# A selective-scan feed-forward stage: one scan product in place of three, with the order of its products and helpers changed

## The chip, the cores and the metric

The kernel runs on one core of a Trainium2 chip. The metric is the device time of one launch in microseconds; the time before is the median of three runs, 1899.39 us (1897.98 to 1899.96). A core has five engines that run their own instruction queues in order and meet through semaphores: TensorE (PE, matrix products into PSUM), VectorE (DVE), ScalarE (ACT), GpSimd (POOL, which here works on SBUF alone) and SyncE (SP).

## The reference, cut to what matters

`x` has 64 batches of 128 tokens and 128 features. Four blocks follow one another, each added to `x`: an attention layer, the feed-forward part that is changed here, a second attention layer, and a mixture of experts. The feed-forward part turns each batch's tokens into 64 slices by a softmax, runs a two-way selective scan ("hydra") over the 64 slices, and spreads the result back to the tokens:

```python
sw = softmax((xm @ W_slice.T + b_slice) / temp)                 # per token and head, over 64 slices
st = einsum('bhnc,bhng->bhgc', fx, sw) / (snorm + 1e-05)        # slices, 512 features
z, xBC, dt = split(st @ in_w.T)                                 # 512, 640, 16 columns
dt = softplus(dt + dt_bias)
x, B, C = split(silu(conv3(xBC)))                               # 512, 64, 64
y = scan_forward(x, dt, B, C) + scan_backward(x, dt, B, C)      # 8 heads, state 64, each shifted by one
y = y + x * repeat(x @ fcD_w.T + Dp, 64)                        # the skip term
yg = rmsnorm(y * silu(z)) * norm_w
out = einsum('bhgc,bhng->bhnc', yg @ out_w.T, sw) @ out_w2.T + out_b
```

## The kernel before, in words

All of it is in `ffn0`. The 64 batches go in eight groups of eight (`GB = 8`), so that one group has N = 512 slice columns. A group has two halves. The *front* half (softmax over slices, and the slices) of group g + 1 is cut into 39 pieces, `front(g + 1, k)`, and each engine's queue has these pieces laid between the steps of the *back* half of group g by hand: each call of `point()` emits the next piece. Piece k belongs to token batch j = k // 4; phase 0 transposes the normalized x (L824) and the softmax weights (L837), phase 1 makes the logits (L829 to L831) and transposes the slices (L847), phase 2 transposes the maximum nm (L843), phase 3 adds it (L852) and makes the slices of the batch before (L860 to L862). GpSimd's share is two products: sw = E * rZ in phase 0 (L1241), and the low half of sw in phase 1 (L1247), which L860 waits for. The last group has no front to carry.

The back half on TensorE: the slices by W_fx (L894), then nine chunks of 128 rows of the input product (L905, each 4 x 3 matmuls of high and low halves, L879 to L881) in the order z (chunks 0 to 3), x (4 to 7), B and C (8), into four PSUM banks in turn; then dt (L913, the same lines with 16 columns), the fcD product over the four x chunks (L921) into 8 rows, and B times C (L928). ScalarE and VectorE gate each z chunk (L1364, L1105) and do the three-tap convolution and silu of each x and B/C chunk (L1374, L1112 to L1117, L1383, L1123, L1128). VectorE makes the masked B-C products CBl and CBu (L1164, L1166).

Then the scan, in four pairs of batches (`NT = 4`). The scan is a product with a 64 x 64 matrix per head: decay between two slices times C.B, lower triangle forward and upper backward. For one pair t: GpSimd lays out the decays (`ranges`, L1230, two operations), TensorE sums them (L943, L945), ScalarE takes the exponent (Dec, L1404); TensorE transposes x (L950); VectorE makes three weighted copies of x (XX, L1177: by the skip factor xd, by forward dt, by backward dt) and Wl = Dec * CBl (L1180); GpSimd makes Wu = Dec * CBu (L1269). TensorE adds the skip copy through the identity (L961, 8 products of 64 rows) and both directions (L975, 32 products of 64 x 64). An f32 product leaves two records in the trace. VectorE multiplies by the gate (L1188), ScalarE makes the high half and the square (L1410, L1411), GpSimd the low half and the partial sums (`low`, L1287 to L1294); the low half of the last pair is VectorE's (L1193). TensorE makes the out product (L998) and goes on to the tokens (L1012, L1021 to L1028).

What waits for what around the scan is written out as semaphore waits: L975 waits for XX, Wl and Wu; `ranges` of pair t + 1 waits until L945 of pair t has read Rf, which has one buffer. Each pair on TensorE is: decays, transposes, one piece of the front, skip, both directions, three pieces of the front.

```python
for i, s in ((2, xd[:, t * 8:t * 8 + 8]), (0, v[:, t * 16:t * 16 + 8]),
             (1, v[:, t * 16 + 8:t * 16 + 16])):
    dve.tensor_tensor(XX[:, i, :]..., x3, s.unsqueeze(2).broadcast_to([P, 8, 64]), ALU.mult).then_inc(s_XX, 1)
```

## Time and profile before

| what | value |
|---|---|
| median of 3 runs | 1899.39 us |
| the profiled execution's own time | 1902.14 us |
| its span, first to last instruction | 1900.3 us |
| mean granted TensorE clock | 0.859 of full |
| instructions | 43767 |
| busy: PE / DVE / ACT / POOL | 1378.7 / 1122.9 / 879.3 / 820.9 us |

The page gives each engine's busy time over the whole span. The span covers four blocks of different character, so the stretches of the feed-forward groups have to be read by themselves: by windows cut at the first instruction of each group (L894), by the groups of instructions with what ended the idle time ahead of them, and by the timeline of single pairs. A busy time joins overlapping records of an engine; pipelined products overlap in it. Clock 1.0 is 2.4 GHz, 0.5 is 1.2 GHz.

### The profile page before, as it was taken

How to read it: one execution, taken by the hardware profiler on the slowest of the kernel's cores; microseconds unless marked ns; L12 is line 12 of the kernel's file. 1: busy time of each engine (PE TensorE's matmuls, PEld its weight loads, DVE VectorE, ACT ScalarE, POOL GpSimd, SP SyncE). 2: the span in 40 equal slices, each digit the busy share in tenths (PEclk: the TensorE clock that was granted, in tenths of full speed). 3: DMA queues.
4: the chain of work that ended last, by engine and by line, in shares of the span. 5: the costliest groups of instructions: out<-in, count | busy, mean ns of one | idle time of the engine just before them, and what ended most of it. 6: DMA issues, size and time to landing. Idle time of an engine off the chain costs nothing. (4 is left out here: it accounts for less than half of the span.)

```text
span 1900.3 us, 43767 instructions
## 1 busy us (share of the span) xinstructions
PE 1378.7 (73%) x14812; PEld 987.8 (52%) x14886; DVE 1122.9 (59%) x2714; ACT 879.3 (46%) x1861; POOL 820.9 (43%) x924
## 2 busy tenths in 40 slices
PE   3578836989899898998989989757940001999980
PEld 3467624455564555645556455436840001999970
DVE  6478845565756657565575665446863110777764
ACT  2467725454554545444454453225731111776650
POOL 0288813160431605225052160412705775677770
PEclk9699957899999999998999999787555555999995
DMA  4390020000000000000000000020001112444438
GB/s 120 45 156 3 0 101 1 1 2 2 1 2 1 2 1 1 2 1 2 1 2 2 1 2 1 1 105 7 1 0 38 52 54 68 133 137 139 138 101 265
DMA packets 105978, 80.28 MB, mean 42 GB/s; under 512 B 11036, under 2 KB 100648, under 8 KB 105206
## 3 DMA queue, kind: packets, MB, share of 16 engines
q1 hardware_dynamic: 88694, 57.37, 12.5%
q0 software_dynamic: 8704, 16.93, 2.5%
q10 hardware_dynamic: 8448, 4.20, 0.7%
q8 instruction: 85, 1.39, 0.3%
q14 instruction: 47, 0.39, 0.1%
HBM read 33.62 MB, written 31.74 MB: 34 GB/s over the span
## 5 line engine op out<-in xcount | busy, mean ns | idle before, releaser
L1241 POOL TENSOR_TENSOR t_b_sw<-t_b_E,t_b_rZ 128x512 f32<-128x512 f32 x64 | 66.7, 1042 | 398.0 <-DVE t_b_rZ L1064 396.6
L2004 POOL DMA_INDIRECT moe_outs<-t_f_yo,t_f_XR x144 | 173.4, 1204 | 78.2 <-issue 56.6
L1913 PE MATMUL PS<-t_IDB,t_f_XR 128*128 128x128 bf16 x288 | 28.2, 221 | 184.4 <-DMA t_f_XR<-moe_rows 183.7
L1851 POOL DMA_INDIRECT moe_rows<-t_d_XR,t_d_pos x128 | 122.8, 959 | 75.3 <-issue 40.3
L1928 PE MATMUL PS<-t_f_xT,t_d_wall 128*128 128x256 bf16 x432 | 118.8, 275 | 1.9 <-issue 1.8
L1247 POOL TENSOR_TENSOR t_b_swb<-t_b_sw,t_b_swb 128x512 bf16<-128x512 f32 x64 | 73.8, 1153 | 104.3 <-ACT t_b_swb L1326 103.2
L1929 PE MATMUL PS<-t_f_xT,t_d_wall 128*128 128x256 bf16 x432 | 118.4, 274 | 0.0
L1930 PE MATMUL PS<-t_f_xT,t_d_wall 128*128 128x256 bf16 x432 | 118.3, 274 | 0.0
L1913 PEld LDWEIGHTS PS<-t_IDB,t_f_XR 128*128 128x128 bf16 x288 | 19.4, 99 | 185.6 <-DMA t_f_XR<-moe_rows 185.6
L881 PE MATMUL PS<-t_b_sth,t_b_winl 128*128 128x512 bf16 x287 | 108.8, 379 | 0.8
L879 PE MATMUL PS<-t_b_sth,t_b_winh 128*128 128x512 bf16 x287 | 109.0, 380 | 0.1
L880 PE MATMUL PS<-t_b_stl,t_b_winh 128*128 128x512 bf16 x273 | 103.5, 379 | 0.2 <-issue 0.2
L1977 DVE TENSOR_TENSOR t_f_hf<-t_f_sg,PS 128x512 f32<-128x512 f32 x72 | 49.5, 688 | 74.4 <-ACT t_f_sg L1960 71.6
L583 ACT ACTIVATE t_a_PT<-PS,t_a_ncf 128x128 f32<-128x128 f32 x256 | 72.9, 369 | 40.7 <-PE PS L500 40.7
L486 POOL TENSOR_TENSOR t_a_PT<-t_a_PT,t_a_MT 128x512 f32<-128x512 f32 x64 | 81.2, 1268 | 5.9 <-ACT t_a_PT L583 5.0
L1213 DVE SCALAR_TENSOR_TENSOR t_b_UU<-PS,t_b_R,t_b_UU 128x512 bf16<-128x512 f32 x64 | 48.0, 749 | 53.6 <-ACT t_b_UU L1430 53.5
L544 DVE SCALAR_TENSOR_TENSOR t_a_PT<-PS,t_a_cf,t_a_MT 128x128 f32<-128x128 f32 x256 | 72.0, 344 | 12.0 <-issue 5.8
L1944 PE MATMUL PS<-t_f_wt,t_f_hh 128*128 128x128 bf16 x432 | 76.1, 219 | 2.7 <-DVE t_f_yo L1993 2.6
L511 PE MATMUL PS<-t_a_PT,t_a_VX 128*32 128x128 f32 x1024 | 58.1, 282 | 27.2 <-issue 24.6
L1945 PE MATMUL PS<-t_f_wt,t_f_hh 128*128 128x128 bf16 x432 | 76.1, 219 | 0.0
L1946 PE MATMUL PS<-t_f_wt,t_f_hl 128*128 128x128 bf16 x432 | 76.1, 219 | 0.0
L1987 DVE TENSOR_TENSOR t_f_hl<-t_f_hf,t_f_hh 128x768 bf16<-128x768 f32 x72 | 69.0, 958 | 10.1
(385 smaller groups left out, 4683.5 us busy)
## 6 DMA issues: line engine op xcount, KB each, us to landing
t_f_wt<-t_d_wall SPq DMA_DIRECT2D x72, 192.0 KB
moe_rows<-t_a_fill SPq DMA_DIRECT2D x1, 9360.0 KB, 68.8
t_f_XR<-moe_rows SPq DMA_DIRECT2D x72, 130.0 KB
t_g_y<-moe_outs SPq DMA_DIRECT2D x32, 256.0 KB, 6.0
t_X<-in_x SPq DMA_DIRECT2D x8, 512.0 KB, 7.4
out_x<-t_X ACTq DMA_DIRECT2D x16, 256.0 KB, 6.0
t_d_w<-in_dw SPq DMA_DIRECT2D x1, 3072.0 KB, 14.3
t_b_WinT<-in_bWin SPq DMA_DIRECT2D x1, 2336.0 KB, 8.8
```

Source lines behind the costliest of these rows:

```text
L486: pool.tensor_tensor(pt, pt, MT[:, :].unsqueeze(1).broadcast_to([P, HS, P]), ALU.mult).then_inc(s_pa, 1)
L879: pe.matmul(o, wh_(k), xh_(k), start=(k == 0), stop=False)
L880: pe.matmul(o, wh_(k), xl_(k), start=False, stop=False)
L881: last = pe.matmul(o, wl_(k), xh_(k), start=False, stop=(k == n - 1))
L1851: pool.indirect_dma_start(XS, bass.IndirectOffsetOnAxis(pos[:, k, b:b + 1], 0), XR[:, r, k, j, :], None).then_inc(s_sc[r], 16)
L1928: pe.matmul(o, wall[:, wh], xh, start=True, stop=False)
L1929: pe.matmul(o, wall[:, wh], xl, start=False, stop=False)
L1930: last = pe.matmul(o, wall[:, wl], xh, start=False, stop=True)
L1944: pe.matmul(o, hh[:, p, q], wt[:, r % WD, 0, wc], start=(k == 0), stop=False)
L1945: pe.matmul(o, hh[:, p, q], wt[:, r % WD, 1, wc], start=False, stop=False)
L1946: last = pe.matmul(o, hl[:, p, q], wt[:, r % WD, 0, wc], start=False, stop=(k == 2))
L2004: pool.indirect_dma_start(YS, bass.IndirectOffsetOnAxis(XR[:, r, j, P:P + 1].bitcast(I32), 0), yo[:, r, j, :], None, bounds_check=2 * C["B ...
```

## The change

The scan matrix is now built before the decay is known. Per pair, GpSimd makes Gm = dt_f * CBl + dt_b * CBu (`scans`: two spreads and a sum) for all four pairs while the chunks run, and later Gt = xd * identity (`skip`). VectorE adds that diagonal (Gm + Gt) and multiplies by Dec (`weigh`). TensorE then needs one product per head and half (16 a pair instead of 8 + 32) with plain x, which ScalarE copies from PSUM (`decay`). To have its operands early the order of the products is changed: dt first, then B/C and x chunks (8, 4, 5, 6, 7), then z, into three banks, with bank 0 for the small ones. The fcD product goes to four column tiles of 32 (one per x chunk) whose sum is taken by the product with S8 that replaces the transposes of L936. Rf, XX and W have two buffers, and the steps and pieces of the front are laid out anew on all four engines.

Lines of the diff that only rename or repeat are left out, as are most removed lines, which stand in the listing above; indentation is cut. Setup and host side:

```diff
+    GS = 4
...
 def T(name, shape, dt=F32):
...
-fcT = T("fcT", [P, KC * 8])
+fcT = T("fcT", [P, KC * 32])
+S8 = T("S8", [P, 8])
+IDM = T("IDM", [P, G])
...
 def _(dve):
+    for r in range(2):
+        q = slice(64 * r, 64 * r + 64)
+        dve.tensor_copy(IDM[q, :], IDF[q, 64 * r:64 * r + 64])
+    dve.tensor_tensor(S8[:, :], IDF[:, 0:8], IDF[:, 32:40], ALU.add)
+    dve.drain()
+    for k in range(2, KC):
+        dve.tensor_tensor(S8[:, :], S8[:, :], IDF[:, 32 * k:32 * k + 8], ALU.add)
+        dve.drain()
...
+xdh = T("xdh", [P, N])
+Rf = T("Rf", [P, 2, 2, N])
...
-Wl = T("Wl", [P, N])
-Wu = T("Wu", [P, N])
-XX = T("XX", [P, 3, N])
+Gm = T("Gm", [P, GS, N])
+Gt = T("Gt", [P, 2, N])
+W = T("W", [P, 2, N])
+XX = T("XX", [P, 2, N])
...
+CONV = (8, 4, 5, 6, 7)
+BANK = {8: 1, 4: 2, 5: 3, 6: 1, 7: 2, 0: 3, 1: 1, 2: 2, 3: 3}
...
+"bWfx": c(a["L0_ffn_W_fx"].T), "bWo2": chunked(ow.T), 
+"bfc": chunked(np.pad(a["L0_ffn_hy_fcD_w"].T, ((0, 0), (0, 24)))),
```

TensorE:

```diff
+        def chunk(m, s):
+            split3(PS[:, BANK[m], :], lambda k: winh[:, k, m * P:(m + 1) * P],
...
+                   lambda k: stl[:, k, :], s)
...
         for t in range(NT):
...
+            last = split3(PS[:, 0, t * 16:(t + 1) * 16], lambda k: sth[:, k, q], lambda k: stl[:, k, q],
+                          lambda k: winh[:, k, 1152:1168], lambda k: winl[:, k, 1152:1168], None,
+                          arrive=g * 4 if t == 0 else None)
         last.then_inc(s_dt, 1)
...
+        chunk(8, s_u)
+        chunk(4, s_u)
+        chunk(5, s_u)
+        pe.wait_ge(s_c1, g * 5 + 1)
+        chunk(6, s_u)
+        pe.wait_ge(s_v, g + 1)
+        pe.wait_ge(s_cx, g * 5 + 1)
+        pe.sem_inc(s_null, 1)
+        for j in range(GB):
+            last = pe.matmul(PS[64 * (j % 2):64 * (j % 2) + 64, 0, (j // 2) * G:(j // 2 + 1) * G],
+                             cB[:, 0, j * G:(j + 1) * G], cB[:, 1, j * G:(j + 1) * G], start=True, stop=True)
+        last.then_inc(s_cb, 1)
+        point()
+        pe.wait_ge(s_c1, g * 5 + 2)
+        chunk(7, s_u)
         pe.wait_ge(s_c1, g * 5 + 3)
-            last = pe.matmul(PS[0:8, 2, :], fcT[:, k * 8:(k + 1) * 8], cx[:, k, :],
+        chunk(0, s_z)
+        pe.wait_ge(s_c1, g * 5 + 4)
+        chunk(1, s_z)
+        pe.wait_ge(s_CB, g + 1)
         pe.wait_ge(s_cx, g * 5 + 5)
...
+        for k in range(KC):
+            q = 32 * k
+            last = pe.matmul(PS[q:q + 32, 0, :], fcT[:, q:q + 32], cx[:, k, :], start=True, stop=True,
+                             tile_position=(0, q))
+        last.then_inc(s_xq, 1)
+        point()
+        pe.wait_ge(s_c1, g * 5 + 5)
+        chunk(2, s_z)
         pe.wait_ge(s_xs, g + 1)
...
         for t in range(NT):
+            last = pe.matmul(PS[:, 0, t * 8:(t + 1) * 8], xdh[:, t * P:(t + 1) * P], S8[:, :],
+                             start=True, stop=True)
         last.then_inc(s_xd, 1)
+        point()
+        pe.wait_ge(s_zs, g * 4 + 1)
+        chunk(3, s_z)
+        def ahead(t):
...
             pe.wait_ge(s_Rf, n * 2 + 1)
+            if t == 0:
+                pe.wait_ge(s_xa, g + 1)
+            else:
+                pe.wait_ge(s_Dec, n)
+            pe.matmul(PS[:, 0, :], UF[:, :], Rf[:, t % 2, 0, :], start=True, stop=False)
             pe.wait_ge(s_Rf, n * 2 + 2)
+            pe.matmul(PS[:, 0, :], UB[:, :], Rf[:, t % 2, 1, :], start=False, stop=True).then_inc(s_seg, 1)
+            if t == 0:
+                pe.wait_ge(s_zs, g * 4 + 2)
+            else:
+                pe.wait_ge(s_xc, n)
             for c in range(KC):
...
             last.then_inc(s_xt, 1)
+        def scan(t):
+            n = g * NT + t
...
+                pe.wait_ge(s_zs, g * 4 + 4)
+            else:
+                pe.wait_ge(s_yg, n * 2)
+            pe.wait_ge(s_xc, n + 1)
+            pe.wait_ge(s_W, n + 1)
+            pe.sem_inc(s_null, 1)
             for c in range(KC):
                 for r in range(2):
...
-                    pe.matmul(PS[:, 2 + r, c * G:(c + 1) * G], XX[q, 2, c * P:(c + 1) * P],
-                              IDF[q, 64 * r:64 * r + 64], start=(c == 0), stop=False,
-                            last = pe.matmul(o, XX[q, d, h * 64:(h + 1) * 64], Wd[q, h * G:(h + 1) * G],
-                                             start=False, stop=(d == 1), skip_group_check=True)
+                    for h2 in range(2):
+                        h = 2 * c + h2
+                        o = PS[64 * h2:64 * h2 + 64, 2 + r, c * G:(c + 1) * G]
+                        last = pe.matmul(o, XX[q, t % 2, h * 64:(h + 1) * 64], W[q, t % 2, h * G:(h + 1) * G],
+                                         start=True, stop=True)
+            last.then_inc(s_Y, 1)
+        def points(k):
+            for _ in range(k):
+                point()
+        ahead(0)
+        points(1)
+        ahead(1)
+        points(2)
+        scan(0)
+        points(2)
+        ahead(2)
+        points(2)
+        scan(1)
+        points(2)
+        ahead(3)
+        points(2)
+        scan(2)
+        points(2)
+        scan(3)
+        points(3)
         pe.wait_ge(s_ygl, g * (NT - 1) + NT - 1)
         pe.wait_ge(s_ygd, g + 1)
```

VectorE (`taps`, `silu` and `gate` keep their instructions and take the chunk from CONV and BANK):

```diff
+        wait(dve, s_G, g * NT)
...
+        dve.tensor_tensor(v3, PS[:, 0, 0:NT * 16].rearrange("p (t h) -> p t h", h=16),
...
+        point()
+        point()
+        taps(0)
+        point()
...
+        taps(1)
+        silu(0)
+        point()
+        taps(2)
+        silu(1)
+        point()
+        taps(3)
+        silu(2)
+        point()
...
+        cbp = PS[:, 0, 0:NT * G].rearrange("p (t l) -> p t l", l=G)
...
+        taps(4)
+        silu(3)
+        point()
+        silu(4)
+        gate(0)
+        point()
+        gate(1)
+        point()
+        point()
+        gate(2)
+        point()
+        dve.wait_ge(s_xd, g + 1)
+        dve.tensor_tensor(xd[:, :].rearrange("p (t h) -> p t h", h=8),
+                          PS[:, 0, 0:NT * 8].rearrange("p (t h) -> p t h", h=8),
+                          Dp[:, :].unsqueeze(1).broadcast_to([P, NT, 8]), ALU.add).then_inc(s_xa, 1)
+        point()
+        gate(3)
+        def weigh(t):
...
-            for i, s in ((2, xd[:, t * 8:t * 8 + 8]), (0, v[:, t * 16:t * 16 + 8]),
-                         (1, v[:, t * 16 + 8:t * 16 + 16])):
-                dve.tensor_tensor(XX[:, i, :].rearrange("p (h c) -> p h c", c=64), x3,
+            dve.wait_ge(s_G, n + 1)
+            wait(dve, s_Y, n - 1)
+            dve.tensor_tensor(Gm[:, t % GS, :], Gm[:, t % GS, :], Gt[:, 1, :], ALU.add)
...
-            dve.tensor_tensor(Wl[:, :].rearrange("p (h l) -> p h l", l=G),
-                              CBl[:, t, :].unsqueeze(1).broadcast_to([P, 8, G]), ALU.mult).then_inc(s_W, 1)
+            dve.drain()
+            dve.tensor_tensor(W[:, t % 2, :], Dec[:, :], Gm[:, t % GS, :], ALU.mult).then_inc(s_W, 1)
+        def gated(t):
+            n = g * NT + t
+            dve.wait_ge(s_Y, n + 1)
             for r in range(2):
...
+        point()
+        weigh(0)
+        point()
+        weigh(1)
+        point()
+        point()
+        gated(0)
+        point()
+        point()
+        weigh(2)
+        point()
+        point()
+        gated(1)
+        point()
+        point()
+        weigh(3)
+        point()
+        gated(2)
+        point()
+        point()
+        point()
+        gated(3)
+        point()
+        dve.wait_ge(s_ygh, g * NT + NT)
+        dve.tensor_tensor(pair_cols(ygl, NT - 1), pair_cols(zs, NT - 1), pair_cols(ygh, NT - 1),
+                          ALU.subtract).then_inc(s_ygd, 1)
+        point()
```

GpSimd:

```diff
 def _(pool):
     def ranges(n, t):
-        wait(pool, s_seg, n)
+        wait(pool, s_seg, n - 1)
         for d, M in enumerate((LTM, UTM)):
...
+                Rf[:, t % 2, d, :].rearrange("p (h l) -> p h l", l=G),
...
+    def spread(dst, per_head, per_col):
+        pool.tensor_tensor(dst.rearrange("p (h l) -> p h l", l=G),
+                           per_head.unsqueeze(2).broadcast_to([P, 8, G]),
+                           per_col.unsqueeze(1).broadcast_to([P, 8, G]), ALU.mult)
+    def scans(n, t):
+        wait(pool, s_W, n - GS + 1)
+        spread(Gm[:, t % GS, :], dv[:, 0, t * 16:t * 16 + 8], CBl[:, t, :])
+        spread(Gt[:, 0, :], dv[:, 0, t * 16 + 8:t * 16 + 16], CBu[:, t, :])
+        pool.drain()
+        pool.tensor_tensor(Gm[:, t % GS, :], Gm[:, t % GS, :], Gt[:, 0, :], ALU.add)
+        pool.drain()
+    def skip(n, t):
+        wait(pool, s_W, n)
+        spread(Gt[:, 1, :], xd[:, t * 8:t * 8 + 8], IDM[:, :])
+        pool.drain().then_inc(s_G, 1)
     def front(g, k):
...
+        def points(k):
+            for _ in range(k):
+                point()
+        n = g * NT
+        points(6)
...
-            pool.tensor_tensor(Wu[:, :].rearrange("p (h l) -> p h l", l=G),
-                               CBu[:, t, :].unsqueeze(1).broadcast_to([P, 8, G]), ALU.mult).then_inc(s_Wp, 1)
+        ranges(n, 0)
+        points(2)
+        pool.wait_ge(s_CB, g + 1)
+        scans(n, 0)
+        points(1)
+        ranges(n + 1, 1)
+        points(1)
+        scans(n + 1, 1)
+        points(1)
+        scans(n + 2, 2)
+        points(2)
+        scans(n + 3, 3)
+        points(1)
+        pool.wait_ge(s_xa, g + 1)
+        skip(n, 0)
+        points(1)
+        points(1)
+        ranges(n + 2, 2)
+        skip(n + 1, 1)
+        points(1)
+        skip(n + 2, 2)
+        points(1)
+        ranges(n + 3, 3)
+        points(3)
+        skip(n + 3, 3)
+        points(1)
+        low(n, 0)
+        points(4)
+        low(n + 1, 1)
+        points(3)
+        low(n + 2, 2)
+        points(1)
+        low(n + 3, 3)
```

ScalarE:

```diff
+        def slot(i):
+            if i < 2:
+                wait(act, s_zs, g * 4)
+            elif i < 7:
+                act.wait_ge(s_cx, g * 5 + i - 1)
...
+                act.wait_ge(s_zs, g * 4 + i - 6)
+        def tap(i):
+            m = CONV[i]
+            act.wait_ge(s_u, g * 5 + i + 1)
+            if m < 8:
...
+            act.activation(cx[:, m - 4, :] if m < 8 else Dec[:, :], PS[:, BANK[m], :], ACT.Identity,
+                           bias=cb[:, m - 4:m - 3], scale=cw[:, 3 * m - 10:3 * m - 9]).then_inc(s_c0, 1)
+        def tanh(i):
+            m = CONV[i]
+            act.wait_ge(s_c1, g * 5 + i + 1)
+            slot(i)
+            act.activation(tn[:, i % 2, :], cx[:, m - 4, :] if m < 8 else Dec[:, :],
+                           ACT.Tanh).then_inc(s_tc, 1)
+        def tanh_z(m):
+            act.wait_ge(s_z, g * 4 + m + 1)
+            slot(5 + m)
+            act.activation(tn[:, (5 + m) % 2, :], PS[:, BANK[m], :], ACT.Tanh).then_inc(s_tz, 1)
+        point()
...
+        point()
+        tap(0)
+        point()
+        tap(1)
+        tanh(0)
+        point()
+        tap(2)
+        tanh(1)
+        point()
+        tap(3)
+        tanh(2)
+        point()
+        point()
+        tap(4)
+        tanh(3)
+        point()
+        tanh(4)
+        tanh_z(0)
+        point()
+        tanh_z(1)
+        point()
...
+        act.copy(xdh[:, :], PS[:, 0, :]).then_inc(s_xs, 1)
+        point()
+        tanh_z(2)
+        point()
+        point()
+        tanh_z(3)
+        def decay(t):
...
+            act.wait_ge(s_xt, n + 1)
+            wait(act, s_Y, n - 1)
+            act.copy(XX[:, t % 2, :], PS[:, 1, :]).then_inc(s_xc, 1)
+        def halves(t):
+            n = g * NT + t
...
+        def points(k):
+            for _ in range(k):
...
+        decay(0)
+        points(1)
+        decay(1)
+        points(4)
+        decay(2)
+        points(1)
+        halves(0)
+        points(3)
+        decay(3)
+        points(1)
+        halves(1)
+        points(3)
+        halves(2)
+        points(1)
+        halves(3)
+        points(2)
         for i in range(KC):
```

## Rows read from the trace of the kernel before

**Rows 1.** The page, part 1: busy time of each engine.

```profile
PE 1378.7 (73%) x14812; PEld 987.8 (52%) x14886; DVE 1122.9 (59%) x2714; ACT 879.3 (46%) x1861; POOL 820.9 (43%) x924
```

**Rows 2.** Windows: us, busy PE PEld DVE ACT POOL, clock, DMA; groups 1-8, 7, 5, 8.

```profile
333.20:1264.60 931.40, 834.65 (x8468) 510.11 (x8536) 548.73 (x1111) 436.34 (x791) 304.68 (x296) 0.95 0.01 1
...
1045.60:1161.20 115.60, 104.01 (x1089) 64.34 (x1099) 71.95 (x148) 57.87 (x106) 40.27 (x39) 0.99 0.01 1
...
806.30:926.40 120.10, 108.79 (x1089) 66.56 (x1099) 71.95 (x148) 57.98 (x106) 40.27 (x39) 0.94 0.01 2
...
1161.20:1264.60 103.40, 87.17 (x845) 50.66 (x850) 45.20 (x84) 31.13 (x49) 22.83 (x23) 0.90 0.00 1
```

**Rows 3.** Windows: the scan stage of the third group.

```profile
615.00:655.00 40.00, 33.02 (x479) 23.96 (x483) 30.72 (x59) 20.12 (x40) 30.09 (x30) 0.91 0.01 2
```

**Rows 4.** Waits of TensorE in groups 2 to 7: total, times, longest.

```profile
PE PS L975 <- DVE t_b_Wl L1180: 27.5, 24, 1.4
```

**Rows 5.** Timeline of the third group's first pair: start, duration, engine.

```profile
615.00 0.60 ACT L1404 ACTIVATE t_b_Dec<-PS 128x512 f32<-128x512 f32 x1 [1.02 <-PE PS L945]
...
615.85 0.68 DVE L1177 TENSOR_TENSOR t_b_XX<-PS,t_b_xd 128x512 f32<-128x512 f32 x1
...
616.67 1.11 PE L961 MATMUL PS<-t_IDF,t_b_XX 64*128 64x64 f32 x16
617.16 1.04 POOL L1230 TENSOR_TENSOR t_b_Rf<-t_b_dtA,t_b_LTM 128x512 f32<-128x512 f32 x1
617.64 1.11 DVE L1180 TENSOR_TENSOR t_b_Wl<-t_b_Dec,t_b_CBl 128x512 f32<-128x512 f32 x1
618.16 1.49 POOL L1230 TENSOR_TENSOR t_b_Rf<-t_b_dtA,t_b_UTM 128x512 f32<-128x512 f32 x1
...
618.85 0.34 PE L975 MATMUL PS<-t_b_Wl,t_b_XX 64*64 64x64 f32 x8 [1.07 <-DVE t_b_Wl L1180]
...
619.94 0.22 PE L843 MATMUL PS<-t_IDB,t_b_nm 128*8 128x128 bf16 x1
...
621.85 0.61 PE L837 MATMUL PS<-t_IDB,t_b_swb 128*128 128x128 bf16 x8
```

**Rows 6.** Timeline of TensorE: fcD product, and first product, third group.

```profile
607.59 3.60 PE L921 MATMUL PS<-t_b_cx,t_b_fcT 128*8 128x512 f32 x8
...
570.75 1.94 PE L894 MATMUL PS<-t_b_TT,t_b_WfxT 128*64 128x512 f32 x8 [0.63 <-DVE t_X L1219]
```

**Rows 7.** Groups of instructions, groups 2 to 7: count | busy, mean ns | idle before.

```profile
L1241 POOL TENSOR_TENSOR t_b_sw<-t_b_E,t_b_rZ 128x512 f32<-128x512 f32 x48 | 50.0, 1042 | 310.0 <-DVE t_b_rZ L1064 310.0
L1247 POOL TENSOR_TENSOR t_b_swb<-t_b_sw,t_b_swb 128x512 bf16<-128x512 f32 x48 | 55.3, 1153 | 82.6 <-ACT t_b_swb L1326 81.8
L1287 POOL TENSOR_TENSOR t_b_stl<-t_b_zs,t_b_sth 128x512 bf16<-128x512 f32 x18 | 24.1, 1339 | 0.0
L1292 POOL TENSOR_TENSOR t_b_cx<-t_b_cx 128x256 f32<-128x256 f32 x24 | 17.3, 722 | 0.0
L1269 POOL TENSOR_TENSOR t_b_Wu<-t_b_Dec,t_b_CBu 128x512 f32<-128x512 f32 x24 | 30.6, 1273 | 30.4 <-ACT t_b_Dec L1404 30.4
L1123 DVE SCALAR_TENSOR_TENSOR t_b_cx<-t_b_tn,t_b_cx 128x512 f32<-128x512 f32 x24 | 20.4, 848 | 3.0
L1317 ACT COPY t_b_xnT<-PS 128x256 bf16<-128x256 bf16 x48 | 17.7, 368 | 19.7 <-PE PS L824 19.6
```

**Rows 8.** Timeline: the third group's first chunk product and last stl.

```profile
576.63 0.38 PE L879 MATMUL PS<-t_b_sth,t_b_winh 128*128 128x512 bf16 x1
576.71 0.69 DVE L1095 TENSOR_TENSOR t_b_stl<-PS,t_b_sth 128x512 bf16<-128x512 f32 x1 [0.17 <-ACT t_b_sth L1355]
...
577.28 0.38 PE L879 MATMUL PS<-t_b_sth,t_b_winh 128*128 128x512 bf16 x1
```

**Rows 9.** Last group: the stretch without cover, then the out product's first.

```profile
1189.40:1231.20 41.80, 29.35 (x384) 17.82 (x382) 20.69 (x37) 11.33 (x19) 22.25 (x22) 0.82 0.00 1
...
1231.24 0.63 PE L880 MATMUL PS<-t_b_stl,t_b_whoh 128*128 128x512 bf16 x1 [2.71 <-DVE t_b_stl L1193]
```

175 lines of the change are left out of this document (24 added, 151 removed).

## The prediction, made before the changed kernel was run

> **What bounds it now.** I read the page first, then stretches, then waits and the timeline. TensorE is busy for 1378.7 us of the 1900.3 us span [rows 1], so the question is what it does where the change lies. The change touches the eight group passes of the feed-forward part, 931.4 us from the first one's start to the last one's end [rows 2]. The seven that carry the next group's front half take (931.4 - 103.4) / 7 = 118.3 us each; the last carries none and takes 103.4. In a whole group TensorE is busy for 104.0 to 108.8 us, VectorE for 72.0, ScalarE for 57.9, GpSimd for 40.3: TensorE's own work and the waits in its queue are the length of a group. The reader should see too that groups of the same instructions differ: 115.6 us at a granted clock of 0.99, 120.1 at 0.94 [rows 2]. The clock is at the lower of its levels (1.2 of 2.4 GHz) for part of the scan stage, where TensorE is busy for 33 of 40 us at 0.91 [rows 3].
>
> The largest single wait there is for VectorE's product with the decay: 27.5 us in 24 pairs of six groups, 1.1 us a pair [rows 4]. One pair in order of time shows why [rows 5]: the skip transposes (L961) start at 616.67, their last work ends at 617.78, and the scan product (L975) starts at 618.85, when the product Wl is there. That product took 1.11 us and GpSimd's neighbour 1.49 where the one before it took 1.04; they stand end to end, not side by side.
>
> **What is removed, per whole group.**
> - Skip product and wait: 618.85 - 616.67 = 2.2 us a pair of windows, four pairs, 8.7 us [rows 5]. The diagonal now rides in the weights.
> - Scan product: 64 records a pair become 32. They run from 618.85 to where the next work (L843) starts at 619.94, 1.1 us; half is 0.55, four pairs 2.2 us [rows 5].
> - fcD product: eight records, 3.60 us, one after the other into 8 columns. The first product of a group (L894) has eight records of the same length on 64 columns that alternate between the two halves of the array, in 1.94 us: two of those run side by side [rows 6]. No row has four tiles of 32 columns. The bounds are 3.60 (no overlap) and a quarter, 0.90; I take 0.95, since the nearest row shows the halves overlapping in full. That gives back 2.65 us.
> The sum is 13.5 us. The transposes of xd become products with the same moving width of 8; nothing.
>
> The Trainium skill (TensorEngine Tiling (Array Packing), Available Configurations) has four tiles of 32 columns working at once; by it the fcD product is an estimated 0.9 us. The trace shows this only for two halves.
>
> **What is added.** On ScalarE one copy of x a pair, 0.60 us by the exponent of the same size [rows 5], 2.4 a group in an engine busy for half its time. On VectorE the three products from PSUM (0.68 each [rows 5]) and the product Wl go, two products of whole tiles come, at 0.69 when alone (L1123's shortest form; its mean is 0.85 [rows 7]); about 5 us less a group, and no gain, as it is not the bound. The few setup operations cost at most 1.5 us, once; I count 1 in the last group's round figure.
> On GpSimd Wu goes, 4 x 1.27 = 5.1 us. Each pair gets two spreads at 1.04, a sum at about 1.2 and a spread for the skip at 1.04, so 4 x 4.3 = 17.3. It grows by 12 us, to 52 of some 113: not full by the average. But it works in order, and the front half's sw and its low half (1.04 and 1.15 [rows 7]) stand in the same queue. From the moment CB is there to the last half that the out product needs, I count three ranges pairs (6.2), the scans (13.4), four skips (4.2), six sw and five low halves (12.0) and the yg low halves (5.9: twice 2.4 with the two sums behind them, and one 1.15 [rows 7]), 41.7 us in a stretch that TensorE would leave about 48.
>
> To this comes the collision [rows 5]. Two whole-tile operands of VectorE make GpSimd wait and the other way round. In that stretch VectorE has eight weighing operations and two silu of 0.69, and some ten short ones of the norm: up to 9 us more. So GpSimd and TensorE end up about level, and I laid the queue out pair by pair by these durations. **New waits of TensorE:**
> - Start: dt comes first and wants the fourth stl at once. It ends at 577.40, the first product starts at 576.63 and three quarters of dt's first tile is done in 0.25 [rows 8]: 0.8 with the signal. Nothing else covers it, since the chunks that did now stand behind.
> - Second token's low half behind scans(0), sw and ranges(1), which is 3.4 + 1.04 + 2.1 + 1.15 from CB on, plus collisions: 0.8.
> - Third token's low half behind scans(1), scans(2), sw, scans(3): 2.1.
> - Pair 0 and 1: VectorE does weigh(0) and weigh(1) ahead of the front's Z and maximum; each of them waits for GpSimd (skip(1) waits for W(0), then skip(2) for W(1), and the low half is queued behind): 1.1, 1.1 and 0.7.
> - The copy of x stands ahead of the front's xnT on ScalarE: twice 0.60, then 0.37, and two signals, against two blocks of transposes at 0.6 on TensorE [rows 5, 7]: 0.75, twice where nothing else is late.
> - Sixth token: ScalarE reaches swb and mT late behind halves(1): 1.2.
> - End: gated(3) now stands behind the front's Z chain, but the old tail was as long: 0.3.
> These are 9.6 us; 1.1 of it replaces waits of 0.35 and 0.18 that those places have already. So 13.5 - 8.5 = **5 us net** per whole group, 35 us for seven. The clock I leave where it is: TensorE still stops and goes in the scan stage. If that is wrong it is worth up to 3 us a group either way, about what separates 115.6 at 0.99 from the mean of 118.3 [rows 2].
>
> **Last group.** Here nothing covers the scan stage: from the fcD product to the out product 41.8 us, in which TensorE is busy for 29 at a clock of 0.82 [rows 9]. The order of now runs seg, exponent, weights, product, gate for one pair after another. After: the first chunk product of a group stands 5.9 us after its start (576.63 against 570.75 [rows 6, 8]), so dt ends near 1167. Three records take 0.65 us [rows 8], so chunks 8, 4, 5 and 6 (48 records) end at 1177.5; tap, taps, silu and CB follow in 3.5: 1181. Scans and ranges(1) take GpSimd 15.5 + 1 for collisions, then skip(0) 1.1: 1198.6. From there its queue (two ranges pairs, three skips, a wait for W(1), two yg low halves and the first part of the third) is 15 us. With 2 for signals between engines the out product begins at about 1216 instead of at 1231.2: **15 us** less.
>
> Sum: 35 + 15 = 50. The profiled execution took 1902.1 us (its span and 1.8 around it), so 1852; the median of the three runs is 2.7 lower, and 1902.1 - 50 - 2.7 is 1849.
>
> **The rivals.**
> 1. GpSimd is hidden (24 in 100). My queue assumes most collisions happen; if the front's operations fall into the gaps, only the start's 0.8, xnT's 1.5 and about half of the rest stay, and with fewer gaps the clock holds. Then 11 us a group and 18 in the last, 95: 1805. For it speaks that GpSimd's waits for rZ are 310 us in six groups, slack that it now has [rows 7].
> 2. The 32-column tiles run one after another (10 in 100): 8 x 2.65 = 21 more: 1870.
> 3. The same kind of waits as mine, half as long again, 4 us more a group (10 in 100): 1877.
> 4. **Slower** (14 in 100): GpSimd's queue sets the pace of the pairs. Its place is skip(t), which waits for W(t-1) while sw or the low half of the front stands behind it, and TensorE stops at the front's product with swb. Each pair then pays a full round, which I price as two whole-tile operations of VectorE, each blocked by one of GpSimd's (0.69 + 1.04 twice, less what was counted), some 2.5 us more a pair. It decides from 15.7 us of new waits a group (13.5 removed, and 15 / 7 from the last group); with 8.5 + 10 they are 18.5, so 7 x 5 us slower than no gain, less the last group's 15: 1902 + 35 - 15 - 3 = 1919. Against it: the queue holds 42 us of own work in 48.
> 5. The parts cancel (4 in 100): 1899. That the change doesn't do what it says is in this: the products and the queue order are plain in the diff.
>
> The Trainium skill (SBUF — State Buffer, Who interferes with whom) says that the pair of ports that VectorE and GpSimd share is an exclusive lock, held for a whole instruction, and speaks against moving work to GpSimd. If every one of the 14 whole-tile operations of VectorE in the scan and chunk stages added its full length to the queue, GpSimd would be the bound, and the sum would go to rival 4. The end-to-end rows of the pair agree with the lock; how often it strikes after the change no row shows.
>
> **The numbers.** The forecast itself has 38 in 100, with 1835 to 1865 as its own range (2 us a group either way). The range of 1800 to 1886 holds it and rivals 1 to 3. A measurement of this kernel tells 0.2%, about 4 us, from no change. Faster: 38 + 24 + 10 + 10 = 82 in 100; same 4; slower 14.
>
> **What would show it.** In the profile after: a whole group at 112 to 114 us; the waits for Wl gone from TensorE's list, and in their place waits for swb from GpSimd, for Tn and nm from VectorE and for xnT; the fcD product at about 1 us from first to last start (3.6: rival 2); GpSimd's wait for rZ down from 310 us to under 100, and its busy time up by 12 a group; the out product of the last group at about 50 us after its chunk stage begins. I am wrong if the groups are under 109 us (waits were overcounted), or over 118 with TensorE waiting for GpSimd in each pair.

## The result, and the profile after

The changed kernel takes 1891.34 us (median of 12 runs, 1879.39 to 1901.11); the kernel before, run beside it, 1899.68 (12 runs). The ratio is 0.9949, 95% interval 0.9926 to 0.9973: 0.5% faster, where 2.7% were forecast. The profiled execution took 1893.04 us with a span of 1891.2.

The page of the changed kernel, part 1: TensorE's work fell by 66 us and GpSimd's rose by 110 against [rows 1], with some 2,900 instructions fewer (40894 against 43767).

```profile
PE 1312.6 (69%) x13301; PEld 940.1 (50%) x13382; DVE 1113.3 (59%) x2655; ACT 892.1 (47%) x1893; POOL 931.0 (49%) x1020
```

Windows of the changed kernel: groups 2 to 7, group 2, group 3, group 8; then three stretches of 4 us from the longest wait of group 3 on, two in its scan stage, and from CB to the out product in group 2. The last two run from the out product to the end of the group, in groups 2 and 3. Columns as in [rows 2].

```profile
449.50:1163.50 714.00, 594.32 (x5402) 359.65 (x5463) 426.30 (x835) 356.48 (x660) 323.33 (x306) 0.95 0.01 1
449.50:565.50 116.00, 96.08 (x900) 58.74 (x910) 71.22 (x140) 59.32 (x110) 53.92 (x51) 0.97 0.01 1
565.50:685.80 120.30, 100.67 (x900) 60.69 (x911) 70.93 (x140) 59.44 (x110) 53.91 (x51) 0.93 0.01 1
1163.50:1254.80 91.30, 74.36 (x657) 42.04 (x662) 41.45 (x76) 34.22 (x54) 37.05 (x35) 0.94 0.01 1
585.50:589.50 4.00, 0.26 (x3) 0.14 (x3) 3.76 (x5) 0.37 (x1) 2.26 (x2) 0.81 0.00 0
589.50:593.50 4.00, 4.00 (x33) 2.68 (x33) 3.70 (x7) 2.24 (x5) 0.00 (x0) 0.50 0.02 4
593.50:597.50 4.00, 3.95 (x23) 1.99 (x23) 3.20 (x9) 1.07 (x3) 2.25 (x3) 0.84 0.00 0
625.50:629.50 4.00, 3.23 (x15) 2.13 (x16) 3.10 (x9) 1.53 (x4) 3.83 (x4) 0.50 0.02 4
629.50:633.50 4.00, 3.65 (x17) 1.88 (x15) 1.68 (x3) 1.47 (x4) 0.52 (x2) 0.65 0.01 2
478.60:531.60 53.00, 41.83 (x399) 25.09 (x403) 39.60 (x74) 30.51 (x62) 43.94 (x41) 1.00 0.01 1
...
531.60:565.50 33.90, 31.26 (x346) 22.47 (x347) 13.20 (x35) 13.98 (x23) 5.34 (x7) 1.00 0.01 1
650.20:685.80 35.60, 32.95 (x346) 22.90 (x348) 13.20 (x35) 13.98 (x23) 5.34 (x7) 0.95 0.01 2
```

To be seen here. First, **the whole gain lies in the last group**: 91.3 us against 103.4 [rows 2], 12.1 less. Groups 2 to 7 take 714.0 / 6 = 119.0 each, and the seven whole groups, from 332.9 to 1163.5, 118.7; before they took 118.3. Second, the work did go: TensorE is busy for 594.3 / 6 = 99.1 us a group where it was 106.7 (640.0 us in 709.3 before), and idle for 19.9 where it was 11.6. Third, whole groups have the same instructions and different lengths: groups 1 and 2 take 116.6 and 116.0 us, the five others 118.3 to 120.3. In all seven TensorE's clock falls to the lower level (1.2 of 2.4 GHz) behind the longest wait, in group 3 behind a stretch in which TensorE was busy for 0.26 us of 4; it stays there for some 7 us (3 to 3.5 in groups 4 and 5). The five longer ones have the lower level again in the scan stage, where TensorE stops and goes (group 1 too, for 3.5 us). Behind the out product the lengths are two: 33.9 us at full clock, and 35.6 in the four groups in which 3 to 3.5 us there are at the lower level.

Waits of TensorE in groups 2 to 7: total, times, longest.

```profile
PE PS L857 <- DVE t_b_nm L1128: 34.8, 18, 4.1
PE PS L874 <- POOL t_b_swb L1351: 17.1, 24, 1.5
PE PS L844 <- ACT t_b_xnT L1437: 16.1, 22, 1.3
PE PS L866 <- ACT t_b_mT L1453: 14.3, 18, 0.9
PE PS L838 <- DVE t_b_xhl L1099: 7.2, 6, 1.2
PE PS L893 <- DVE t_b_stl L1279: 6.8, 6, 1.2
...
PE PS L893 <- DVE t_b_stl L1145: 2.7, 6, 0.5
```

The 27.5 us for Wl [rows 4] are gone. In their place stand 34.8 for nm, 17.1 for swb, 16.1 for xnT and 14.3 for mT (mT is the one of the four that was in the list of before, with 10.0). The first is 5.8 us a group and has a single wait of 4.1 in it. The timeline of the third group shows that wait and what leads to it:

```profile
573.83 1.28 ACT L1510 ACT_TABLE_LOAD   x1
...
575.43 1.28 ACT L1512 ACT_TABLE_LOAD   x1
...
577.00 1.28 ACT L1457 ACT_TABLE_LOAD   x1
...
578.29 0.60 ACT L1457 ACTIVATE t_b_E<-PS 128x512 f32<-128x512 f32 x1
...
578.79 0.77 ACT L1494 ACTIVATE t_b_Dec<-PS,t_b_cb,t_b_cw 128x512 f32<-128x512 f32 x1
...
579.59 0.74 DVE L1164 SCALAR_TENSOR_TENSOR t_b_Dec<-PS,t_b_cw,t_b_Dec 128x504 f32<-128x504 f32 x1 [5.20 <-ACT t_b_Dec L1494]
...
585.27 1.04 POOL L1316 TENSOR_TENSOR t_b_Rf<-t_b_dtA,t_b_LTM 128x512 f32<-128x512 f32 x1
585.30 3.00 DVE L1180 SCALAR_TENSOR_TENSOR t_b_cB<-t_b_tn,t_b_Dec 64x512 f32<-64x512 f32 x2
586.27 1.49 POOL L1316 TENSOR_TENSOR t_b_Rf<-t_b_dtA,t_b_UTM 128x512 f32<-128x512 f32 x1
588.50 0.69 DVE L1128 TENSOR_REDUCE t_b_nm<-PS 128x8 bf16<-128x512 f32 x1 [0.19 <-issue]
...
589.24 0.27 PE L857 MATMUL PS<-t_IDB,t_b_nm 128*8 128x128 bf16 x1 [4.07 <-DVE t_b_nm L1128]
```

dt is now the first product, so ScalarE meets the softplus ahead of the first tap: three table loads of 1.28 us, one each for its exponent, its logarithm and, behind them, E of the front. The first tap starts at 578.79, VectorE has by then waited 5.20 us for it, and everything behind it is late: silu(0) (3.00 us, beside GpSimd's two ranges of 1.04 and 1.49), then the maximum nm, for which TensorE waits 4.07 us.

GpSimd in group 2, from CB on (CBu is VectorE's product that ends CB), and the start of the out product; GpSimd's operations between the last two of its rows are left out.

```profile
478.59 0.41 DVE L1217 TENSOR_TENSOR t_b_CBu<-PS,t_b_UTM 128x252 f32<-128x252 f32 x1
...
479.11 1.04 POOL L1322 TENSOR_TENSOR t_b_Gm<-t_b_dv,t_b_CBl 128x512 f32<-128x512 f32 x1 [7.35 <-DVEq L1219]
...
486.22 1.61 POOL L1351 TENSOR_TENSOR t_b_swb<-t_b_sw,t_b_swb 128x512 bf16<-128x512 f32 x1
...
502.15 1.50 POOL L1316 TENSOR_TENSOR t_b_Rf<-t_b_dtA,t_b_LTM 128x512 f32<-128x512 f32 x1 [0.18 <-issue]
...
508.39 1.04 POOL L1322 TENSOR_TENSOR t_b_Gt<-t_b_xd,t_b_IDM 128x512 f32<-128x512 f32 x1 [0.63 <-DVE t_b_W L1246]
...
531.60 0.38 PE L893 MATMUL PS<-t_b_sth,t_b_whoh 128*128 128x512 bf16 x1 [1.24 <-DVE t_b_stl L1279]
```

Waits of GpSimd in the same stretch:

```profile
POOL t_b_swb L1351 <- ACT t_b_swb L1446: 4.3, 2, 3.1
POOL t_b_Gt L1322 <- DVE t_b_W L1246: 2.0, 2, 1.4
```

From 479.11 to 507.8 GpSimd has no wait of over 0.24 us: ranges, scans, skips, and between them the front's sw and its low half, for which TensorE waits (L874). From CBu to the out product are 53.0 us, of which GpSimd is busy for 43.9. In group 1 and the five longer groups, where the clock falls in the scan stage, it is 54.6 to 55.6 us with the same work of GpSimd.

The sizes of the steps, in the timeline and the groups of instructions (groups 2 to 7):

```profile
603.04 1.07 PE L955 MATMUL PS<-t_b_cx,t_b_fcT 128*32 128x512 f32 x8
...
622.87 0.69 PE L1008 MATMUL PS<-t_b_W,t_b_XX 64*64 64x64 f32 x32
...
L1351 POOL TENSOR_TENSOR t_b_swb<-t_b_sw,t_b_swb 128x512 bf16<-128x512 f32 x48 | 58.2, 1212 | 85.1 <-ACT t_b_swb L1446 82.2 <-issue 2.9
L1345 POOL TENSOR_TENSOR t_b_sw<-t_b_E,t_b_rZ 128x512 f32<-128x512 f32 x48 | 52.4, 1091 | 232.6 <-DVE t_b_rZ L1114 228.8 <-issue 3.9
...
L1331 POOL TENSOR_TENSOR t_b_Gm<-t_b_Gm,t_b_Gt 128x512 f32<-128x512 f32 x24 | 30.4, 1268 | 3.4
...
1221.78 0.63 PE L894 MATMUL PS<-t_b_stl,t_b_whoh 128*128 128x512 bf16 x1 [4.07 <-POOL t_b_stl L1407]
```

### The profile page after: what moved, and what is told of

It is laid out like the page before. It is cut to its first block and busy times, and to the rows that moved or that the text cites. A ratio compares the mean times of both kernels' runs of the same rounds, so it can differ in the third digit from the quotient of the medians.

```text
span 1891.2 us, 40894 instructions
## 1 busy us (share of the span) xinstructions
PE 1312.6 (69%) x13301; PEld 940.1 (50%) x13382; DVE 1113.3 (59%) x2655; ACT 892.1 (47%) x1893; POOL 931.0 (49%) x1020
## 5 line engine op out<-in xcount | busy, mean ns | idle before, releaser
L2092 PE MATMUL PS<-t_f_xT,t_d_wall 128*128 128x256 bf16 x432 | 118.3, 274 | 0.0
L2093 PE MATMUL PS<-t_f_xT,t_d_wall 128*128 128x256 bf16 x432 | 118.3, 274 | 0.0
L894 PE MATMUL PS<-t_b_stl,t_b_winh 128*128 128x512 bf16 x288 | 112.6, 391 | 2.1 <-issue 1.1
L893 PE MATMUL PS<-t_b_sth,t_b_winh 128*128 128x512 bf16 x264 | 104.2, 395 | 0.4
L2140 DVE TENSOR_TENSOR t_f_hf<-t_f_sg,PS 128x512 f32<-128x512 f32 x72 | 49.5, 687 | 75.3 <-ACT t_f_sg L2123 73.0
L1593 ACT ACTIVATE t_b_UU<-PS,t_b_R 128x512 bf16<-128x512 f32 x64 | 44.0, 687 | 71.6 <-PE PS L1062 71.6
L511 PE MATMUL PS<-t_a_PT,t_a_VX 128*32 128x128 f32 x1024 | 58.1, 282 | 27.1 <-issue 24.4
```

The lines of the kernel that those rows point to most:

```text
L893: pe.matmul(o, wh_(k), xh_(k), start=(k == 0), stop=False)
L894: pe.matmul(o, wh_(k), xl_(k), start=False, stop=False)
L2092: pe.matmul(o, wall[:, wh], xl, start=False, stop=False)
L2093: last = pe.matmul(o, wall[:, wl], xh, start=False, stop=True)
```

## The experiments

Each ratio is to the kernel before, run on the same chip in the same session; each time is a median. "At 116.0" and the like are lengths of whole groups from the profile of one execution, cut at the first instruction of each (L908); waits are those of TensorE in groups 2 to 7.

**The wait for nm.** Three kernels shorten the chain that leads to it. The first takes ScalarE's logarithm out, and the table loads that it brings.

```diff
-act.activation(dv[:, 2, :], dv[:, 1, :], ACT.Ln, bias=1.0).then_inc(s_sp, 1)
+act.activation(dv[:, 2, :], dv[:, 1, :], ACT.Exp, scale=-1.0).then_inc(s_sp, 1)
```

> The changed kernel with the logarithm of the softplus replaced by another exponent (the logarithm is left out of the computation), so that ScalarE loads two tables of 1.28 us less per group ahead of the first tap. Theory A (the wait of 4.1 us per group that TensorE has for the maximum L1128 comes from the softplus chain standing ahead of the first tap in ScalarE's queue, which makes VectorE late): the wait falls by about 2.6 us in each of seven groups, the kernel takes 16 to 20 us less than the changed kernel, ratio to the kernel before 0.985 to 0.987. Theory B (VectorE is late by the collision of its silu with GpSimd's ranges alone): the tables are idle time, ratio stays at 0.993 to 0.997.

Measured: 1873.16 us, 0.9882 (0.9851 to 0.9914). The longest wait for nm fell from 4.1 to 2.4 us (1.7, where 2.6 were expected), and all seven groups stand at 116.0 to 116.6. The ratio lies between the two ranges, nearer to Theory A, and clear of the changed kernel's: the chain through ScalarE is real, but not all of the wait, and the length is that of the changed kernel's shorter groups and no less. The second lets GpSimd's ranges(0) wait until silu(0) is done:

```diff
 pool.wait_ge(s_dv, g * 2 + 2)
+pool.wait_ge(s_cx, g * 5 + 1)
 ranges(n, 0)
```

> The changed kernel with one wait more on GpSimd: ranges(0) begins after silu(0), in the 7 us in which GpSimd waits for CB anyway. Theory B (collision): silu(0) is back from 3.0 us to 1.4, the wait of TensorE for the maximum falls by 1.6 to 2.0 us in seven groups, 11 to 14 us less than the changed kernel, ratio to the kernel before 0.987 to 0.990. Theory A alone (the softplus chain): the time that silu(0) gives back is taken up elsewhere in the chain, ratio 0.993 to 0.997.

Measured: 1881.22 us, 0.9901 (0.9872 to 0.9929), groups of 115.1 to 120.3, longest wait for nm 2.8. With the ranges out of the way silu(0) takes 1.38 us, where it took 3.00. Both causes show in that wait: without the table loads it is 1.7 us shorter, without the collision 1.3. In time this run's interval just touches that of the changed kernel. The third moves the softplus behind the second tap and the first tanh, and leaves nothing out:

```diff
 point()
-act.wait_ge(s_dv, g * 2 + 1)
-act.activation(dv[:, 1, :], dv[:, 1, :], ACT.Exp, scale=-1.0)
-act.drain()
-act.activation(dv[:, 2, :], dv[:, 1, :], ACT.Ln, bias=1.0).then_inc(s_sp, 1)
 point()
 tap(0)
 point()
 tap(1)
 tanh(0)
+act.wait_ge(s_dv, g * 2 + 1)
+act.activation(dv[:, 1, :], dv[:, 1, :], ACT.Exp, scale=-1.0)
+act.drain()
+act.activation(dv[:, 2, :], dv[:, 1, :], ACT.Ln, bias=1.0).then_inc(s_sp, 1)
```

VectorE's end of it (the wait for s_sp and what follows up to s_dv) goes from behind taps(0) and its point to behind silu(1).

> The changed kernel with ScalarE's softplus (exponent and logarithm, with their table loads) moved from ahead of the first tap to behind the second tap and first tanh, and VectorE's end of it behind silu(1). Nothing is left out. Theory A (in a whole group TensorE's wait of about 4 us for the maximum nm at the seventh point is made by the softplus standing ahead of the first tap): the longest wait for nm falls from 4.1 to under 2 us, a group ends at 116 us as with the logarithm left out, time over the kernel before 0.986 to 0.989 (the changed kernel 0.995). Rival B (it is GpSimd's ranges(0), that strike silu(0), so the softplus' place does not matter; or the softplus end is then late for CB): ratio 0.993 to 0.998, the wait for nm stays over 3 us or one for CB takes its place.

Measured: 1867.92 us, 0.9859 (0.9827 to 0.9891). Theory A in time and in the wait (longest 1.4 us). The move takes both causes away at once: ranges(0) needs the softplus too, so it now comes behind silu(0), which takes 1.39 us. Windows of this kernel, groups 5 and 3, and its waits for nm and for the fcD product:

```profile
793.50:906.30 112.80, 94.07 (x900) 57.47 (x911) 69.72 (x140) 58.96 (x110) 53.67 (x51) 1.00 0.01 1
561.70:677.80 116.10, 97.45 (x902) 58.73 (x912) 69.82 (x141) 58.90 (x110) 53.66 (x51) 0.97 0.01 1
```

```profile
PE PS L857 <- DVE t_b_nm L1128: 12.7, 17, 1.4
PE PS L955 <- issue: 10.1, 6, 1.7
```

Two of its groups have the full clock throughout and take 112.8 us, the others 114.5 to 116.2. A wait ahead of the fcD product (L955, up to 1.7 us, 10.1 in six groups where it was 0.9) has grown. I took it for a wait for CB. The timeline of group 3 says otherwise: CBu started at 587.53, 8 us earlier, and L955 starts 0.1 us after VectorE's silu of the last x chunk (L1175), which takes 1.54 us beside GpSimd's ranges (0.69 is its shortest).

```profile
594.20 1.54 DVE L1175 SCALAR_TENSOR_TENSOR t_b_cx<-t_b_tn,t_b_cx 128x512 f32<-128x512 f32 x1
...
595.85 1.07 PE L955 MATMUL PS<-t_b_cx,t_b_fcT 128*32 128x512 f32 x8 [1.68 <-issue]
```

The next run, made on the wrong reading, places the softplus right behind the first tap:

```diff
 tap(0)
+act.wait_ge(s_dv, g * 2 + 1)
...
 point()
 tap(1)
 tanh(0)
-act.wait_ge(s_dv, g * 2 + 1)
...
```

> As the kernel with the softplus later, but ScalarE does it right behind the first tap instead of behind the second and the first tanh, VectorE's end of it as there (behind silu(1)). Nothing is left out. Theory A (in that kernel TensorE's new wait of up to 2.6 us ahead of the fcD product is for CB, and CB comes late by GpSimd and VectorE taking the softplus late; ScalarE's order decides): that wait falls to under 1 us, ratio 0.980 to 0.985. Rival B (the logarithm's table loads then stand ahead of the second tap and the wait for nm comes back by 1 to 2 us): 0.986 to 0.991.

Measured: 1882.52 us, 0.9924 (0.9894 to 0.9954). The longest wait ahead of the fcD product is 1.7 us still, which fits a wait for the silu (in the kernel with CB earlier, below, CB comes 2.3 us sooner and this wait is 1.8). It is a little slower than either theory said, and rival B's wait for nm did not come back (longest 1.4); what changed is that CB comes at 27.1 us of a group where it comes at 25.9 with the softplus behind tanh(0), and that the waits for Tn rose from 4.8 to 9.8 us.

**Is TensorE's work the length of a group?** One kernel puts the fcD product back into a single tile of 32 columns, one chunk after the other (the copy and the product behind it then take these 32 rows alone); one gives the tiles to the kernel before and nothing else.

```diff
-last = pe.matmul(PS[q:q + 32, 0, :], fcT[:, q:q + 32], cx[:, k, :], start=True, stop=True,
-                 tile_position=(0, q))
+last = pe.matmul(PS[0:32, 0, :], fcT[:, q:q + 32], cx[:, k, :],
+                 start=(k == 0), stop=(k == KC - 1))
```

> The changed kernel with the fcD product in one tile of 32 columns that adds up four chunks, as before the change, in place of four column tiles. In the trace the tiles take 1.1 us against 3.6. If TensorE is the bound where this product stands, 2.5 us in each of eight groups come back: 18 to 20 us slower than the changed kernel, ratio to the kernel before 1.004 to 1.006. If the engines behind TensorE set the pace there (GpSimd's scans and low halves), the product is covered: ratio 0.995 to 0.999.

Measured: 1881.44 us, 0.991 (0.9885 to 0.9935): below both ranges, and not slower than the changed kernel (the intervals overlap). Groups at 115.9 to 119.5; in groups 2 to 7 the waits for swb are 9.3 us where they were 17.1, those for xnT 7.8 where they were 16.1.

> The kernel before with the four column tiles and the product with S8 alone. If the tile gain reaches the end, 2.5 us in each of eight groups: ratio to the kernel before 0.989 to 0.991. The rival: in the order of before, the B-C product behind it waits for the silu of B and C, which ends only 0.5 us before the serial product does, so that the gain turns into that wait: ratio 0.997 to 1.000.

Measured: 1894.27 us, 0.9988 (0.9966 to 1.0011). This is the rival's ratio. The 2.65 us a group that the tiles take off TensorE come back in part as a wait for VectorE's silu of B and C (5.9 us in 8 times). No gain of the tiles shows in either kernel.

Then more work on TensorE: the scan product of each pair issued twice, and chunk 6 issued twice just ahead of the wait for nm.

```diff
+for rep in range(2):
     for c in range(KC):
         for r in range(2):
...
                 last = pe.matmul(o, XX[q, t % 2, h * 64:(h + 1) * 64], W[q, t % 2, h * G:(h + 1) * G],
                                  start=True, stop=True)
```

> The changed kernel with the scan product of each pair issued twice (64 records in place of 32, the same result written again): this puts back 0.55 to 0.7 us of TensorE's work a pair, 2.2 to 2.8 us a group, at the place where the change took it away. Nothing is left out. Theory A (TensorE's own work in the scan stage still sets the end): all of it shows, 8 groups at 2.2 to 2.8, 18 to 22 us, ratio to the kernel before 1.004 to 1.007. Rival B (in whole groups the other engines set the pace of the pairs and TensorE's waits shrink by as much; only the last group, where nothing covers it, pays, 2 us): ratio 0.995 to 0.998. Rival C (the longer activity keeps the granted clock up, so that it costs nothing or gains): 0.990 to 0.995.

Measured: 1879.46 us, 0.9915 (0.9888 to 0.9942), all seven groups at 116.0 to 116.7. 32 records more a pair cost nothing: this is the ratio of rival C, and the intervals of this kernel and the changed one overlap, so that a gain is not shown.

```diff
 pe.wait_ge(s_c1, g * 5 + 1)
+if more:
+    split3(PS[:, BANK[6], :], lambda k: winh[:, k, 6 * P:7 * P],
+           lambda k: winl[:, k, 6 * P:7 * P], lambda k: sth[:, k, :], lambda k: stl[:, k, :], None)
 chunk(6, s_u)
```

> The changed kernel with chunk 6 of a whole group issued twice (12 more products, about 2.6 us of TensorE's work a group, into the same bank with the same result), just ahead of the place where TensorE waits 4.1 us for nm. Nothing is left out. Theory A (the wait costs twice: its own 4.1 us, and half the granted clock for 6 to 7 us right behind it, because TensorE stood still): the extra work fills the wait, nm waits 1.5 us at that place, the stretch from 24 to 31 us of a group runs at full clock, a group ends 2 to 3.5 us sooner than the changed kernel's 118.6 although it does more, ratio to the kernel before 0.982 to 0.990. Rival B (the fall of the clock has nothing to do with that wait; the extra work is only covered): clock 0.5 at the same place, ratio 0.994 to 0.997. Rival C (it delays the taps and so silu and nm): over 0.998.

Measured: 1885.28 us, 0.9952 (0.9929 to 0.9975). The wait for nm fell to 1.5 us, as the extra products fill it. Windows of this kernel: its third group, and three stretches of 4 us from where the wait was:

```profile
564.10:680.10 116.00, 97.96 (x912) 59.30 (x922) 71.36 (x140) 59.33 (x110) 53.91 (x51) 0.99 0.00 1
584.10:588.10 4.00, 2.51 (x14) 1.00 (x14) 3.76 (x5) 0.37 (x1) 2.26 (x2) 1.00 0.00 0
588.10:592.10 4.00, 3.75 (x34) 2.23 (x36) 3.70 (x7) 2.24 (x5) 0.00 (x0) 0.67 0.00 0
592.10:596.10 4.00, 4.00 (x25) 2.03 (x25) 3.45 (x10) 1.81 (x4) 2.24 (x3) 0.90 0.00 0
```

TensorE is busy for 2.51 us of the 4 where it was for 0.26, and the clock is down for less: 0.67 and 0.90 in the next two stretches, where it was 0.50 and 0.84. So what it did before bears on the clock. But five of seven groups are at 116.0, as the short ones were before, with CB at 29.1 as before (the other two take 119.7 and 119.9). Theory A's second half, that the wait costs twice, fell, and the ratio is rival B's: the time at the lower level behind it was covered.

**What sets 116.0.** In the changed kernel and the three runs that keep its order (the single tile and the two with more work), CB comes at 29.1 us of such a group and the out product at 82.0 to 82.2, 53.0 later; with the softplus later and the clock full at 25.9 and 78.9, again 53.0: both 3.2 us sooner, and so is the end (112.8 for 116.0). (Without the logarithm CB is at 27.4 and the out product at 82.1 all the same, 54.7 later: there the clock falls at 60 us in each group.) From the out product to the end it is 33.9 us at full clock in every one of these kernels. The candidates are GpSimd's queue and the chain of the pairs on VectorE and ScalarE. Two kernels leave out GpSimd's sum in `scans`, and with it the backward direction's part of the weights, with everything else in place:

```diff
 spread(Gt[:, 0, :], dv[:, 0, t * 16 + 8:t * 16 + 16], CBu[:, t, :])
 pool.drain()
-pool.tensor_tensor(Gm[:, t % GS, :], Gm[:, t % GS, :], Gt[:, 0, :], ALU.add)
-pool.drain()
```

> The changed kernel without GpSimd's sum of the two products of B.C and dt (four operations of 1.3 us a group); so the backward direction's part is left out of the weights. Theory A (GpSimd's queue, which has no gap from CB on, sets the end of a group): the out product starts 3 to 5 us sooner after CB than 53.0, a whole group ends at 111.5 to 113.5 at the clock of the 116.0 groups, the last group ends 3 to 5 sooner (it waits for these sums too), ratio to the kernel before 0.972 to 0.980. Rival B (VectorE's and ScalarE's chain of the pairs sets it): the out product at 52 to 53 after CB, groups of 116, only the last group gains, ratio 0.990 to 0.994.

Measured: 1849.23 us, 0.9759 (0.9733 to 0.9786). Five of its groups take 112.5 to 112.6 us, group 1 113.2, and group 2, where the clock falls in the scan stage, 116.8. The timeline (CBu, out product), the third group, and a wait of GpSimd that is new in it:

```profile
591.80 0.41 DVE L1217 TENSOR_TENSOR t_b_CBu<-PS,t_b_UTM 128x252 f32<-128x252 f32 x1
...
641.33 0.38 PE L893 MATMUL PS<-t_b_sth,t_b_whoh 128*128 128x512 bf16 x1 [1.23 <-DVE t_b_stl L1279]
```

```profile
562.70:675.30 112.60, 97.27 (x912) 58.76 (x913) 71.18 (x141) 59.43 (x110) 48.80 (x47) 0.97 0.01 1
```

```profile
POOL t_b_Rf L1316 <- PE PS L983: 2.1, 1, 2.1
```

> The same sum left out (the backward direction's part is missing in the weights) in the kernel with the softplus later. Theory A (GpSimd): out product at 48 to 50 us after CB, whole groups of 108 to 110 at full clock, ratio 0.963 to 0.972 (with the softplus later alone 0.986). Rival B (the pair chain of VectorE and ScalarE): 52 to 53 after CB, ratio 0.982 to 0.985.

Measured: 1830.19 us, 0.9664 (0.9629 to 0.9699), clean groups at 109.2, CBu to the out product 49.5 us. Theory A twice: 5.1 us less of GpSimd's work (48.80 against 53.92) shortens the stretch by 3.5 us and the group by 3.4 to 3.6, with TensorE's instructions untouched. Where the rest went is in the trace: GpSimd now waits 2.1 us until TensorE has read Rf, which it did not before. In the last group, where that wait does not come up, the stretch falls from 37.4 to 31.8 us, by all of the work and a little more. So GpSimd's queue sets this stretch, until some 3.5 us are out of it and its wait for TensorE begins. The third moves CB, with nothing left out:

```diff
+dve.wait_ge(s_cb, g + 1)
...
+dve.drain().then_inc(s_CB, 1)
 taps(3)
 silu(2)
 point()
-dve.wait_ge(s_cb, g + 1)
...
-dve.drain().then_inc(s_CB, 1)
 point()
```

This stands on top of the softplus later.

> The softplus later, and VectorE's two products that make CB ahead of the fourth taps and third silu, right behind the softplus' end. Nothing is left out. Theory A (GpSimd's queue starts at CB and sets the end): CB some 3 us earlier (at 22 to 23 us of a group), the out product 1.5 to 3 us earlier than 78.9, a clean group at 110 to 111.5, ratio 0.972 to 0.981. Rival B (the taps and silu that now stand behind come late for TensorE's z chunks and the fcD product, or the queue waits for xd or for the front's rZ instead): a clean group at 112.5 or more, ratio 0.984 to 0.990.

Measured: 1851.45 us, 0.977 (0.9744 to 0.9795): Theory A by its time. In groups 2 to 7 CB is at 23.6 to 23.9 us, 2.3 sooner, and the out product at 77.4 to 78.5 where it was at 78.9 at full clock, so only 0.4 to 1.5 of it reach the out product; the stretch has grown to 53.8 to 55.0 us, with a first wait of GpSimd for Rf (0.7 us in group 3). Whole groups are at 111.3 to 114.7, none at full clock (0.95 to 0.98), with a mean of 112.9 where it was 114.9. This and the next are the fastest of the kernels that compute everything. With the scan product twice on top:

> As the kernel with CB earlier, with the scan product of each pair issued twice. Nothing is left out. Theory A (TensorE has room in the pairs and more work keeps its clock up, as it did with the softplus later: 0.982 against 0.986): 0.003 to 0.005 under the kernel with CB earlier. Rival B (with the queue started earlier TensorE has no room left): 0.002 to 0.010 over it.

Measured: 1853.82 us, 0.9787 (0.976 to 0.9815); the intervals overlap, so neither theory is told from the other.

**More work with the softplus later, and moves that did not pay.** First the scan product twice on top of the softplus later:

> The softplus later, and the scan product of each pair issued twice. Nothing is left out. Theory A (in the scan stage TensorE's work has room in the waits, and more of it keeps the clock up, where in four of seven groups it fell to half for some 3 us at 64 to 72 us): every whole group at full clock and 112.8 us, ratio to the kernel before 0.979 to 0.983. Rival B (it is a matter of chance which groups run at full clock): groups of 112.8 and 116 as with the softplus later alone, ratio 0.985 to 0.988.

Measured: 1862.48 us, 0.982 (0.9794 to 0.9846). It is Theory A's ratio, but not its groups: five of seven at 112.7 to 114.5, two at 115.9 and 116.7. Together with the first kernel of its kind this suggests that more work on TensorE keeps its clock up in the scan stage, but the intervals of each pair overlap; it is not shown.

ScalarE's copy of x behind the next point, in pairs 1 to 3:

```diff
 decay(0)
+copy_x(0)
 points(1)
 decay(1)
-points(4)
+points(1)
+copy_x(1)
+points(3)
```

> The changed kernel with ScalarE's copy of x in the scan stage behind the next point's work (so behind the front's copy of xnT for two of the pairs). Nothing is left out. Theory A (the copy of x makes TensorE's waits for xnT of 0.6 to 1.3 us, 16 us in six groups, and these set the pace): waits for xnT fall to under 6 us in six groups, 1.5 us less a group, ratio to the kernel before 0.988 to 0.990. Rival B (the next wait, for nm or for swb from GpSimd, takes the time over): xnT falls but nm or swb grow by as much, ratio 0.994 to 0.996. Rival C (the copy is then late for the scan product, that waits for XX): 0.997 to 1.001.

Measured: 1899.61 us, 1.0014 (0.9995 to 1.0032). The wait for xnT fell from 16.1 to 7.4 us, that for mT rose from 14.3 to 20.4, and every group from the second on is at 118.5 to 119.6 with the clock down in the scan stage. It is about the number of rival C, but not its mechanism: no wait for XX is in TensorE's list. It fits rival B's exchange of one wait for another; why the clock is down in each group stays open.

GpSimd's low half of the third token ahead of scans(3), on top of the softplus later, and then with the copy of x moved as well:

```diff
-points(2)
+points(3)
 scans(n + 3, 3)
-points(1)
 pool.wait_ge(s_xa, g + 1)
```

> The softplus later and GpSimd's low half of the third token ahead of scans(3), without the move of the copy of x. Nothing is left out. Theory A (TensorE's wait of 1.3 us for swb in the first pair is GpSimd's order, and real at the end of a group): waits for swb fall from 16.6 to about 10 us in six groups, ratio 0.977 to 0.983 against 0.986 with the softplus later alone. Rival B (the pairs' pace is set by VectorE and ScalarE behind it): swb falls but nm or mT take it over, 0.984 to 0.988. Rival C (scans(3) then comes late for the last pair): over 0.990.

Measured: 1875.19 us, 0.9879 (0.985 to 0.9908). Waits for swb fell from 16.6 to 9.3 us, and one wait for xnT of 3.7 us came up in their place: rival B by its ratio, though it had named nm or mT. It is not told apart from the softplus later alone.

> Three moves on the changed kernel together: softplus behind the second tap, copy of x behind the next point, and GpSimd's low half of the third token ahead of scans(3). Nothing is left out. Theory A (three separate waits: about 4.1, 1.5 and 1.3 us a group, and the clock then stays up): a group at 112 to 113.5 us, ratio to the kernel before 0.976 to 0.983. Rival B (they stand one behind another, so the stage's end is set by one floor, the 116.0 us that the undisturbed groups show): 0.986 to 0.990. Rival C (the three together bring a new wait in the chain of the pairs): over 0.993.

Measured: 1885.91 us, 0.9947 (0.9918 to 0.9976), CBu to the out product 56 to 58 us: rival C. Each of these moves empties one wait of TensorE's list, and with each the stretch from CB to the out product is longer: 55.5 to 57.0 us with the copy moved, 55.3 to 57.0 with the low half moved, where the kernels they stand on have 53.0 to 55.6.

## Why the prediction was wrong

The change does what its forecast said it does, and what it removes has nearly the sizes given. **The step that failed is the sum of new waits in a whole group, 8.5 us net: it has no term for the softplus in ScalarE's queue (4.1 us), and it took GpSimd's queue for level with TensorE where it is the longer one.** TensorE's idle time rose from 11.6 to 19.9 us a group, although 4.3 of wait for Wl (4 x 1.07) had gone: 12.7 us of new waits. Of the 13.5 removed, 9.2 were work and 4.3 wait; the work fell by 7.6. So 4.2 us of the miss is waits and 1.6 work, which with rounding is the 5.7 between 113.3 forecast and 119.0.

Point by point:
- **Removed work: right, and worth nothing.** The scan product is 0.69 us a pair (half of 1.1 was taken), the fcD product 1.07 (0.95), the wait for Wl and the skip products are gone. The Trainium skill (TensorEngine Tiling (Array Packing), Available Configurations and Key Properties) lists four tiles of 32 columns and has different tiles work in parallel; the trace agrees, with 1.07 us against 3.60 [rows 6]. But both tile experiments and the two with more work on the changed kernel say that TensorE's work is no longer what a whole group waits for. The rule that a row can be summed only where its engine is the bound was not applied to the stage after the change.
- **The longest wait for nm was not in my list**, only shorter ones behind weigh(0) and weigh(1). I saw that dt comes first and costed it on TensorE (0.8 for the fourth stl; 0.45 measured). I did not follow it into ScalarE's queue, where it carries the softplus and its table loads past the first tap. 4.1 us a group stood there, as much as the new waits exceed the list (4.2). Moving it back gave 0.9859 for 0.9949, and groups of 114.9 us in the mean for 118.7; what reaches the end is not the filled wait but CB, which comes 3.2 us sooner. Of the other terms, the sum of the two for swb came out (2.9 forecast, 17.1 / 6 = 2.9), by luck, as it stands at other places (in group 2 1.35 us at the third token and 0.4 to 0.5 at each of the next three); the start was 0.45 for 0.8, xnT 2.7 for 1.5, and the last half ahead of the out product (L1279, 6.8 / 6) 1.1 for 0.3.
- **GpSimd's stretch: the work was right, the gaps were missing.** I had 41.7 us of own work from CB to the last half that the out product needs, up to 9 of collisions on top, and about 48 us that TensorE would leave for it. It is busy for 43.9 and waits and pauses for 9.1 more: 4.3 for ScalarE's half of swb, 2.0 for VectorE's W, the rest in short gaps. So 53.0 instead of 48, and that stretch sets the group. That GpSimd and TensorE "end up about level" was the wrong reading of my own sum; a queue that feeds back and forth with two others does not run at its busy time.
- **Collisions were fewer.** Up to 9 us were allowed; in the gapless 29 us the longer ones (ranges at 1.50 and 1.49, a low half at 1.61, sw at 1.43; instead of 1.04, 1.15 and 1.04) add some 2.4. The Trainium skill (SBUF — State Buffer, Who interferes with whom) has the shared ports as a lock for a whole instruction; the trace agrees where such operations meet (W takes 1.38 us beside ranges of 1.50 and 1.49 in group 2, 0.69 alone), and how often they meet had to be measured. VectorE pays as well: the silus of the last two x chunks take 1.20 and 1.54 us in that stretch.
- **The clock** I left where it was. It went from 0.96 to 0.95 over groups 2 to 7, and the scan stage and the stretch behind it tell the groups at 116.0 from those at 118.3 to 120.3. That is within what I priced (3 us a group either way), but on the wrong side.
- **Last group: nearly right.** 12.1 us for 15. CB came 21.0 us after its start (19.8 forecast), the diagonal of the first pair 39.5 (37.4), the out product 58.4 (54.8): the same queue, a little longer than forecast. Here the stage is uncovered, so all of its gain showed; it is the whole gain of the kernel.
- **Rival 4 named the engine**, GpSimd's queue, and priced it at 1919. Its decision point (15.7 us of new waits) was not reached with 12.7. Its place, skip(t) waiting for W(t-1), is 2.0 us in group 2; the queue's length from CB on decided, not that wait.
- **The signs.** The one that I gave for being wrong came: whole groups of 118.7 us in the mean, and TensorE waits for GpSimd's low half four times in a group, once for each pair (L874, 24 times in six groups). GpSimd's wait for rZ fell from 310 us to 228.8, where "under 100" stood; my own sum, 12 us more work in six groups each, gives about 238, so that sign was wrongly worked out.

Summed: the seven whole groups gave +2.5 us where -35 was forecast, the last -12.1 where -15 was; the profiled execution went from 1902.1 to 1893.0.

## What to carry to other kernels

When a change moves work from the busiest engine to an idle one, draw the new chain from the first input of the moved work to its last consumer, with the gaps at signals, and compare that with what is left on the busy engine; the mean load did not show it here (GpSimd was busy for 54 of 116 us and set the length). When a step is moved earlier, list what every engine's queue does for it, table loads too, and who stands behind. To find out what bounds a stage, do both: add work to the engine that you take for busy (a second copy of a product that costs nothing clears it), and take work from the one that you suspect (5.1 us less on GpSimd gave 3.4). And before naming what a wait is for, look up when each candidate was done: CB had been there for 8 us when TensorE stood ahead of the fcD product.

## What the runs showed that I had not expected

- Whole groups of the same kernel in one execution take 116.0 or 118.3 to 120.3 us, or 112.8 and 116.1, with the same instructions. They differ in whether TensorE's granted clock drops to its lower level in the scan stage and behind the out product. Why it drops in one group and not in the next stays open.
- Some 7 us at half the clock behind the wait for nm cost nothing: with 3.5 of them the group was at 116.0 as well. Behind the out product, where GpSimd is nearly idle (5.3 us of 34) and TensorE busy for 31 to 33 us, 3.4 us at half the clock cost 1.7: 35.6 us for 33.9. The same low clock is free in one place and paid in full in the other.
- A table load on ScalarE is 1.28 us, and the logarithm between exponents brings two (with an exponent in its place one of the three loads is left); in the chain that cost more than all of its arithmetic (0.26 us for each activation).
